# A decoder layer on one core: in the attention stage, TensorE's chunk of values moves behind a unit's three turns

## The chip, the cores and the metric

The kernel runs on one core of one Trainium2 chip. The metric is the device time of one execution, in microseconds. Three executions of the kernel before took 828.38, 827.15 and 824.09 us, median 827.15 us. A fourth was recorded by the hardware profiler and is the one that every row below comes from.

## What is computed

The reference is one decoder layer with three parts, each followed by a residual and a layer normalisation: a gated delta rule attention, an attention with two branches (self and cross), and a mixture of experts. The change touches the second part only. Cut to what matters there (batch and reshapes left out):

```python
q  = _ln(_fp8_linear_pertensor(ln_out, wq, ...), qln_w, qln_b)       # per head of 128
k  = _ln(_fp8_linear_pertensor(ln_out, wk, ...), kln_w, kln_b)
v  = _fp8_linear_pertensor(ln_out, wv, ...)
core = _gqa(q, k, v)                     # softmax(q k^T / sqrt(128)) v
qx = _ln(_fp8_linear_pertensor(ln_out, wqx, ...), qxln_w, qxln_b)
kx, vx = split(cond @ w_kv_x.T); kx = _ln(kx, kxln_w, kxln_b)
xout = _gqa(qx, kx, vx)
catq = _div_clamp_fp8(concat([core, xout]), proj_smooth)
return (catq @ wproj.T) * (proj_in_scale * proj_w_scale)
```

## The kernel before

The second part is `stage23` up to about 650 us of the span. Its 1024 tokens are cut into eight tiles of 128, and each tile into four units: units 0 and 1 of a tile are the self attention, 2 and 3 the cross attention, each with eight query heads and four key heads. There are 32 units in a row, numbered n = 0 to 31. Every engine runs the same skewed sequence (`skewed_units`, L1616): step n works on three neighbours, `l` = n-1, `n`, and `m` = n+1. Steps 0 to 7 and 24 to 30 are written out, 8 to 23 are a loop. Each engine executes its own instructions in the order in which they are written, and semaphores join them.

What the engines do in step n:

- TensorE (PE), `unit` at L2005: `scores(n)` (L1957, 32 small matmuls), `turn_p(l)` (L1967, transposes of the probabilities), `chunk(m, 1)` and `chunk(m, 2)` (L1932: the second half of the queries into bank pjB, the keys into pjC), `project(n-2)` (L1984, eight matmuls of the output projection), `chunk(m, 3)` (the values into bank vb), `values(l)` (L1977, probabilities times values), `turn(m, 0)` to `turn(m, 2)` (L1946, transposes of the normalised queries and keys back into pjA, pjB, pjC) and `chunk(m+1, 0)` (the first half of the next unit's queries into pjA). A chunk is four matmuls of 512 columns, or six for keys and values of a cross unit.
- ScalarE (ACT), `unit` at L2176: `mean_square(m, 0)` (L2146, four squares with a sum), `copy_p(l)` (L2196), `mean_square(m, 1)`, `mean_square(m, 2)`, the exponential (L2185), at times one weight cast (L2208), `affine(m, 0)` to `affine(m, 2)` (L2160, out of the turned banks into qT and kT), and `copy_v(m)` (L2166, bank vb into V).
- GpSimd (POOL), `unit` at L2301: three times `inv_dev` (L2289 and L2290, an add and a power, giving `rq`), then the product of probabilities and reciprocal sums (L2308).
- VectorE (DVE), `unit` at L2418: `spread(n)` (L2392, L2394, out of the scores), `scale(m, 0)` to `scale(m, 2)` (L2380, bank times `rq` into `qn`), `add_part` (L2440), at times `tile_sums`, then `inv_sum(n)` (L2399, L2401), `quant_values(l)` (L2409 and five steps of rounding, L404 to L408), at times `tile_out` and `up_low` (L2466). In the first steps it also quantises the next tile's inputs.

The waits that matter: `turn(m, c)` waits for `scale(m, c)`, which waits for `inv_dev(m, c)`, which waits for `mean_square(m, c)`, which waits for `chunk(m, c)`. `scores(n)` waits for `affine(n, 2)`. `chunk(m, 3)` waits for `copy_v(n)`, `copy_v(m)` for `chunk(m, 3)`, `values(l)` for `copy_p(l)` and `copy_v(l)`, and `project` for the rounding of unit n-2.

Of the kernel before, what the change touches and what calls it, by code (L numbers as in the profile page):

```python
# [1648 lines left out]
def due(n):  # L1649

    if n is None or n.reg is None and not 2 <= n.off < UN * NT - 1 or (n.off - 2) % SPAN != SPAN - 1:
        return None
    return n.before(2)
# [56 lines left out]
def stage23(nc, io, X, cut, ew, out):  # L1710

    with ExitStack() as ctx:
# [141 lines left out]
        def chunk_bank(c):  # L1854

            return pj[c] if c < 3 else vb

        def is_self(u):
            return u < UN // 2
# [15 lines left out]
        with nc.Block() as block:  # L1875
# [30 lines left out]
            def _(pe):  # L1906
                def chunk(n, c):

                    u = n.off % UN
                    if c == 3:  # L1910
                        v_used.wait(pe, n.before(), 1)
                    else:
                        tq_used.wait(pe, n.before(), c + 1)
                    if n.reg is None and n.off == 2 and c == 2:
                        cut.wait_low(pe, EARLY + 1)
                    if n.reg is None and c == 0 and n.off % UN == 0 and n.off <= 2 * UN:
                        pe.wait_ge(s_xq, n.off // UN + 1 if n.off < 2 * UN else NT)
                    tile = tile_of(n)
                    if is_self(u):
                        s = (0, 0, 2, 3)[c]  # L1920
                        terms = [(xq[:, bass.ds(tile, 1), s, k, :].rearrange("p a n -> p (a n)"), w[:, u, c, k, :])
                                 for k in range(KT) for w in (w2h, w2l)]
                    elif c < 2:
                        terms = [(xq[:, bass.ds(tile, 1), 1, k, :].rearrange("p a n -> p (a n)"), w[:, u, c, k, :])
                                 for k in range(KT) for w in (w2h, w2l)]
                    else:
                        tok = bass.ds(tile * P, P)
                        terms = [(x, w) for k in range(KT) for x, w in (
                            (ch_[:, k, tok], w2h[:, u, c, k, :]), (ch_[:, k, tok], w2l[:, u, c, k, :]),
                            (cl_[:, k, tok], w2h[:, u, c, k, :]))]  # L1930
                    for j, (x, w) in enumerate(terms):
                        i = pe.matmul(chunk_bank(c)[:], x, w, start=j == 0, stop=j == len(terms) - 1)  # L1932
                    i.then_inc((v_ready if c == 3 else q_ready).sem, 1)

                def tile_of(n):
                    return n.off // UN if n.reg is None else n.reg + n.off // UN

                def turn(n, c):

                    qn_done.wait(pe, n, c + 1)  # L1940
                    bank = pj[c]
                    for j in range(4):
                        dst = bank[:, j * P:(j + 1) * P]
                        if c < 2:
                            dst = bank[:, j // 2 * D:(j // 2 + 1) * D].rearrange("p (b h s) -> p h b s", b=2, h=2)[:, j % 2]
                        i = pe.transpose(dst, qn[:, c, j * P:(j + 1) * P], ident[:])  # L1946
                    i.then_inc(tq_ready.sem, 1)

                def scores(n):
                    tq_used.wait(pe, n, 3)  # L1950
                    sub_done.wait(pe, n.before(), 1)
                    q = n.parity
                    for g in range(4):
                        for b in range(2):
                            s = slice(b * T, (b + 1) * T)
                            for h in range(2):
                                i = pe.matmul(scb[h * T:(h + 1) * T, g * P + b * T:g * P + (b + 1) * T], qT[:, q, g, b, h, :],  # L1957
                                              kT[:, q, g, s], start=True, stop=True)
                    i.then_inc(sc_ready.sem, 1)

                def turn_p(n):
                    p_done.wait(pe, n, 1)
                    pt_used.wait(pe, n.before(), 1)
                    if due(n) is not None:
                        yt_done.wait(pe, part_of(n.before(2)), 1)
                    for g in range(4):
                        i = pe.transpose(ptb[:, g * P:(g + 1) * P], sc[:, n.parity, g * P:(g + 1) * P], ident[:])  # L1967
                    i.then_inc(pt_ready.sem, 1)

                def values(n):  # L1970
                    pt_used.wait(pe, n, 1)
                    v_used.wait(pe, n, 1)
                    y_done.wait(pe, n.before(), 1)
                    for g in range(4):
                        for b in range(2):
                            r = slice(b * T, (b + 1) * T)
                            i = pe.matmul(pv[b][:, g * P:(g + 1) * P], V[r, n.parity, g * P:(g + 1) * P],  # L1977
                                          PT[r, g * P:(g + 1) * P], start=True, stop=True)
                    i.then_inc(pv_ready.sem, 1)
# [7 lines left out]
                def project(k, l):  # L1987
                    cat_done.wait(pe, k, 1)
                    pt_used.wait(pe, l, 1)
                    end = (k.off % UN + 1) * NH2 // UN  # L1990
                    if k.reg is None and k.off < UN:
                        pe.wait_ge(cut.high_done, cut.high_count(cut.chunks("wp")[end // 4 - 1]))
                    products(end - NH2 // PARTS, end)
# [13 lines left out]
                def unit(l, n, m, te):  # L2007
                    if n is not None:
                        scores(n)
                    if l is not None:  # L2010
                        turn_p(l)
                    if m is not None:
                        chunk(m, 1)
                        chunk(m, 2)
                        if due(n) is not None:
                            project(due(n), l)
                        chunk(m, 3)
                    if l is not None:
                        values(l)
                    if m is not None:  # L2020
                        turn(m, 0)
                        turn(m, 1)
                        turn(m, 2)
                    if m is not None and (m.reg is not None or m.off + 1 < UN * NT):
                        chunk(m.after(), 0)

                skewed_units(pe, ahead, unit)

                def x_turn(t):
# [632 lines left out]
```

## Time and profile before

| | |
|---|---|
| three timed executions | 828.38, 827.15, 824.09 us |
| the profiled execution | 823.14 us, of which the span is 821.4 us |
| PE matmul busy | 715.3 us, 87% of the span |
| DVE busy | 664.8 us, 81% |
| ACT busy | 515.0 us, 63% |
| POOL busy | 391.8 us, 48% |
| `scores(0)` to `scores(31)` on PE | 330.91 to 642.98 us |

Busy time is the union of an engine's instructions as the profiler recorded them. Matmuls are pipelined and their ends are modelled, so a matmul's recorded length overlaps the start of the next one, and it is safer to read PE from the starts of its groups. In a row of the timeline the first number is the start in the span, the second the time to the end, and a bracket gives the idle time of the engine ahead of it with what ended it.

### The profile page before, as it was taken

The numbers are of one execution on the slowest core, as the hardware profiler recorded it, in microseconds if no ns is written. First come the engines' busy times: TensorE is split into PE (matmuls) and PEld (weight loads), VectorE is DVE, ScalarE is ACT, GpSimd is POOL, SyncE is SP. The second block draws the span as 40 slices with busy tenths as digits, with TensorE's granted clock in tenths as the row PEclk, the third lists the DMA queues.
The fourth block names the chain that finished last, engine by engine and source line by source line (L and its number), as shares of the span: only waits on it lengthen the run. The fifth ranks groups of instructions, "written<-read, shape, count | busy, mean of one in ns | idle before, by whom it ended". The sixth has DMA issues, their size and how long they took to land.

```text
span 821.4 us, 19233 instructions
## 1 busy us (share of the span) xinstructions
PE 715.3 (87%) x6981; PEld 480.8 (59%) x6981; DVE 664.8 (81%) x1276; ACT 515.0 (63%) x1531; POOL 391.8 (48%) x432
## 2 busy tenths in 40 slices
PE   3699977888889975787799999999999779999996
PEld 1255555566675842454466666666666547777775
DVE  4979899699897986899999999989999984544443
ACT  4489866757157894786677878777878522423231
POOL 1854445346534578766645555555556651000000
PEclk9989999999777999899999999999999999999999
DMA  6021101410583411322300000000003000000000
GB/s 217 3 72 19 43 11 20 101 24 14 124 266 79 130 28 51 104 88 88 142 1 2 1 0 0 0 0 0 1 2 111 1 1 1 14 9 6 6 7 14
DMA packets 59271, 36.98 MB, mean 45 GB/s; under 512 B 41184, under 2 KB 50240, under 8 KB 59200
## 3 DMA queue, kind: packets, MB, share of 16 engines
q1 hardware_dynamic: 59200, 36.03, 15.6%
q8 instruction: 45, 0.74, 0.4%
q14 instruction: 26, 0.21, 0.1%
HBM read 30.99 MB, written 5.03 MB: 44 GB/s over the span
## 4 chain that ended last, share of the span: by engine, by line
PE 34%; DVE 14%; ACT 7%; issue 4%; POOL 2%; DVEq 0%; ACTq 0%; POOLq 0%
PE scb L1957 3%; PE pv L1977 3%; PE vb L1932 3%; PE ptb L1984 3%; PE pjC L1932 3%; ACT qT L2160 3%; PE ptb L2084 3%; PE scb L2084 3%; PE pjB L1932 2%; ACT kT L2160 2%; PE pjA L2059 2%; PE pjC L2059 2%; PE vb L2059 2%; PE pjB L2059 2%; PE ptb L1967 2%
## 5 line engine op out<-in xcount | busy, mean ns | idle before, releaser
L2290 POOL TENSOR_TENSOR rq<-rq,mhalf 128x4 f32<-128x4 f32 x96 | 110.8, 1154 | 7.5
L1232 POOL TENSOR_TENSOR acc<-acc,far 128x488 f32<-128x488 f32 x54 | 57.9, 1073 | 84.3 <-DVE acc L1397 84.3
L1397 DVE SCALAR_TENSOR_TENSOR acc<-ring,cw,acc 128x504 f32<-128x504 f32 x108 | 79.1, 734 | 9.8 <-ACT far L1024 8.6
L2308 POOL TENSOR_TENSOR sc<-sc,rc 128x512 f32<-128x512 f32 x32 | 33.3, 1042 | 77.4 <-DVE rc L2401 77.4
L727 PE MATMUL ring<-region 128*128 128x512 f16 (+1 forms) x156 | 51.1, 342 | 20.8 <-DVE acc L1397 14.9
L1023 ACT ACTIVATE acc<-ring,cw 128x512 f32<-128x512 f32 x54 | 36.9, 683 | 39.1 <-PE ring L729 38.0
L2338 POOL TENSOR_TENSOR gs_xq<-gs_xq,spare 128x1 f32<-128x1 f32 x8 | 1.5, 190 | 123.3 <-DVE gs_xq L2550 123.3
L728 PE MATMUL ring<-region 128*128 128x512 f16 (+1 forms) x156 | 51.1, 341 | 0.0
L729 PE MATMUL ring<-region 128*128 128x512 f16 (+1 forms) x156 | 50.9, 341 | 0.0
L2160 ACT ACTIVATE qT<-pjA,prm 128x512 f32<-128x512 f32 x32 | 24.9, 777 | 39.0 <-PE pjA L1946 39.0
L1957 PEld LDWEIGHTS scb<-kT,qT 128*64 128x64 f32 x1024 | 33.2, 140 | 24.7 <-ACT kT L2160 21.2
L2245 ACT ACTIVATE gs_xq<-pjA 128x352 f32<-128x352 f32 x24 | 11.1, 464 | 57.9 <-PE pjC L2059 57.9
L2531 DVE SCALAR_TENSOR_TENSOR region<-pjC,gs_xq 128x176 f32<-128x176 f32 (+1 forms) x40 | 16.0, 433 | 37.1 <-ACT gs_xq L2245 36.7
L1957 PE MATMUL scb<-kT,qT 128*64 128x64 f32 x1024 | 37.7, 228 | 8.8 <-ACT kT L2160 7.8
L2289 POOL TENSOR_TENSOR rq<-ms,epsw 128x4 f32<-128x4 f32 x96 | 25.1, 262 | 41.6 <-ACT sq L2146 41.4
L1446 DVE TENSOR_TENSOR gs_xq<-gs_xq,Yt 128x31 f32<-128x31 f32 (+15 forms) x93 | 41.6, 447 | 2.1
L1442 DVE TENSOR_TENSOR Yt<-gs_xq,Ue 128x31 f32<-128x31 f32 (+15 forms) x93 | 40.2, 433 | 2.1
L2531 DVE SCALAR_TENSOR_TENSOR region<-vb,gs_xq 128x176 f32<-128x176 f32 (+1 forms) x40 | 16.1, 433 | 31.7 <-ACT gs_xq L2245 31.6
L2245 ACT ACTIVATE gs_xq<-pjB 128x352 f32<-128x352 f32 x24 | 11.1, 463 | 46.6 <-PE vb L2059 46.6
L2409 DVE TENSOR_TENSOR cat<-pv,rsm 128x512 bf16<-128x512 f32 x64 | 39.7, 662 | 0.0
L1977 PEld LDWEIGHTS pv<-PT,V 64*128 64x128 f32 x512 | 31.1, 187 | 13.9 <-issue 13.0
L2146 ACT ACTIVATE sq<-pjB 128x128 f32<-128x128 f32 x128 | 33.9, 288 | 8.3 <-PE pjB L1932 8.3
(365 smaller groups left out, 2289.3 us busy)
## 6 DMA issues: line engine op xcount, KB each, us to landing
region<-in_w SPq DMA_DIRECT2D x8, 512.0 KB, 4.7
region<-in_wproj SPq DMA_DIRECT2D x8, 512.0 KB, 4.0
region<-in_wu SPq DMA_DIRECT2D x4, 704.0 KB, 6.3
gs_xq<-in_w SPq DMA_DIRECT2D x4, 640.0 KB, 5.5
kq<-in_w SPq DMA_DIRECT2D x4, 512.0 KB, 7.1
region<-in_wd SPq DMA_DIRECT2D x4, 512.0 KB, 5.6
ud_dram<-region SPq DMA_DIRECT2D x48, 32.0 KB, 1.7
Ue<-ud_dram SPq DMA_DIRECT2D x3, 512.0 KB, 3.6
```

The costliest lines, as they stand in the source:

```text
L727: pe.matmul(out, stat_h, mov_h, start=start, stop=False)
L728: pe.matmul(out, stat_h, mov_l, start=False, stop=False)
L729: return pe.matmul(out, stat_l, mov_h, start=False, stop=stop)
L1232: pool.tensor_tensor(a[:, :, 3:], a[:, :, 3:], f[:, :, 0:T - 3], ALU.add).then_inc(summed, 1)
L1397: i = v.scalar_tensor_tensor(dst, src, cw[:, c, 3 - tap:4 - tap], dst, ALU.mult, ALU.add)
L1932: i = pe.matmul(chunk_bank(c)[:], x, w, start=j == 0, stop=j == len(terms) - 1)
L1957: i = pe.matmul(scb[h * T:(h + 1) * T, g * P + b * T:g * P + (b + 1) * T], qT[:, q, g, b, h, :], kT[:, q, g, s], start=True, stop=True)
L1977: i = pe.matmul(pv[b][:, g * P:(g + 1) * P], V[r, n.parity, g * P:(g + 1) * P], PT[r, g * P:(g + 1) * P], start=True, stop=True)
L2059: i = pe.matmul(bank[:, 0:FC], a[:, k, tok], wu[:, c, l, k, w0:w0 + FC], start=k == 0 and j == 0, stop=k == KT - 1 and j == 2)
L2084: i = pe.matmul(yb[t.parity][:, 0:D], a[:, q, c], w[:, b, :], start=b == 0 and x == 0, stop=b == NB3 - 1 and x == 2)
L2160: act.activation(dst, pj[c][:], ACT.Identity, bias=lnp[:, 2 * j + 1:2 * j + 2], scale=lnp[:, 2 * j:2 * j + 1]).then_inc(tq_used.sem, 1)
L2290: pool.tensor_tensor(rq[:, c], rq[:, c], mhalf[:], ALU.pow).then_inc(rq_done.sem, 1)
```

## The change

In step n, `chunk(m, 3)` no longer stands between the output projection and `values(l)`. It is issued after `turn(m, 2)` and ahead of `chunk(m+1, 0)`. Nothing is added or removed, on any engine, and no wait is changed. `ahead`, which prepares unit 0, is left as it is.

```diff
@@ -2014,13 +2014,13 @@
                         chunk(m, 2)
                         if due(n) is not None:
                             project(due(n), l)
-                        chunk(m, 3)
                     if l is not None:
                         values(l)
                     if m is not None:
                         turn(m, 0)
                         turn(m, 1)
                         turn(m, 2)
+                        chunk(m, 3)
                     if m is not None and (m.reg is not None or m.off + 1 < UN * NT):
                         chunk(m.after(), 0)
```

## Rows read from the trace of the kernel before

**Rows 1.** Busy time by stretch: start:end, length, then PE, PEld, DVE, ACT, POOL.

```profile
416.00:642.00 226.00, 218.57 (x2117) 144.07 (x2114) 209.99 (x392) 174.08 (x722) 128.81 (x179) 1.00 0.04 11
```

**Rows 2.** Waits, 416 to 642 us: total us, times, longest us.

```profile
DVE qn L2380 <- POOL rq L2290: 8.4, 19, 0.6
PE scb L1957 <- ACT kT L2160: 6.5, 23, 0.4
```

**Rows 3.** Timeline of PE, step 11, whose m = 12 is self.

```profile
451.96 1.15 PE L1957 MATMUL scb<-kT,qT 128*64 128x64 f32 x32 [0.20 <-ACT kT L2160]
453.04 0.66 PE L1967 MATMUL ptb<-identity,sc 128*128 128x128 f32 x4
453.53 1.03 PE L1932 MATMUL pjB<-region,gs_xq 128*128 128x512 f16 x4
...
455.26 1.04 PE L1984 MATMUL ptb<-wp,cat 128*128 128x256 f16 x8
456.13 1.03 PE L1932 MATMUL vb<-region,gs_xq 128*128 128x512 f16 x4
457.09 1.16 PE L1977 MATMUL pv<-PT,V 64*128 64x128 f32 x16
458.18 0.66 PE L1946 MATMUL pjA<-identity,qn 128*128 128x128 f32 x4
...
459.13 0.66 PE L1946 MATMUL pjC<-identity,qn 128*128 128x128 f32 x4
459.71 1.04 PE L1932 MATMUL pjA<-region,gs_xq 128*128 128x512 f16 x4
461.12 1.15 PE L1957 MATMUL scb<-kT,qT 128*64 128x64 f32 x32 [0.38 <-ACT kT L2160]
```

**Rows 4.** Timelines of ACT, POOL and DVE in the same step.

```profile
454.59 0.28 ACT L2146 ACTIVATE sq<-pjB 128x128 f32<-128x128 f32 x1 [0.27 <-PE pjB L1932]
...
460.22 0.77 ACT L2160 ACTIVATE kT<-pjC,prm 128x512 f32<-128x512 f32 x1
...
454.09 1.46 POOL L2290 TENSOR_TENSOR rq<-rq,mhalf 128x4 f32<-128x4 f32 x1
...
456.09 1.01 POOL L2290 TENSOR_TENSOR rq<-rq,mhalf 128x4 f32<-128x4 f32 x1
...
457.34 1.01 POOL L2290 TENSOR_TENSOR rq<-rq,mhalf 128x4 f32<-128x4 f32 x1
...
458.38 0.69 DVE L2380 TENSOR_TENSOR qn<-pjC,rq 128x512 f32<-128x512 f32 x1 [0.38 <-POOL rq L2290]
```

**Rows 5.** Timelines of PE and DVE, steps 9 and 10 (m cross).

```profile
440.07 0.60 PE L1946 MATMUL pjC<-identity,qn 128*128 128x128 f32 x4
442.00 1.15 PE L1957 MATMUL scb<-kT,qT 128*64 128x64 f32 x32 [0.30 <-ACT kT L2160]
450.02 0.60 PE L1946 MATMUL pjC<-identity,qn 128*128 128x128 f32 x4
...
438.52 0.69 DVE L2380 TENSOR_TENSOR qn<-pjC,rq 128x512 f32<-128x512 f32 x1 [0.32 <-POOL rq L2290]
448.65 0.68 DVE L2380 TENSOR_TENSOR qn<-pjC,rq 128x512 f32<-128x512 f32 x1
```

**Rows 6.** The chain that ended last: start, us, a cross unit's chunk of values.

```profile
436.83 1.30 PE vb L1932 x6
```

**Rows 7.** Timelines of PE, DVE and POOL, end of step 4 (m = 5).

```profile
386.11 0.66 PE L1946 MATMUL pjA<-identity,qn 128*128 128x128 f32 x4 [1.63 <-DVE qn L2380]
388.98 1.15 PE L1957 MATMUL scb<-kT,qT 128*64 128x64 f32 x32
...
386.57 0.68 DVE L2380 TENSOR_TENSOR qn<-pjC,rq 128x512 f32<-128x512 f32 x1
...
384.52 1.01 POOL L2290 TENSOR_TENSOR rq<-rq,mhalf 128x4 f32<-128x4 f32 x1
```

## The prediction

> **What bounds the kernel now.** I read the busy time by stretch first, then the waits of the attention stage, then one step after another in the timelines of the four engines. The stage runs from scores(0) to scores(31), 312 of the 821 us, and falls into two regimes.
>
> From about 416 us on, PE is recorded busy for 218.57 of 226 us at a granted clock of 1.00, and DVE for 209.99 [rows 1]. PE looks like the bound, and its one visible wait is that of the scores for the turned keys: 23 times, 6.5 us in total [rows 2]. This invites a wrong reading, that only these 6.5 us can move. The second wait of [rows 2] is the one that counts: 19 times DVE waited for the inverse deviations before it could normalise (8.4 us), and what it waited for is ahead of PE's third turn. I follow it in step 11, with all times counted from the start S of its scores at 451.96 [rows 3]. Chunk 1 starts at S+1.57. Its squares start on ACT at S+2.63; POOL's power on the queries' second half runs from S+4.13, and that on the keys from S+5.38 to S+6.39; DVE normalises the keys from S+6.42 to S+7.11 [rows 4]. PE's third turn starts at S+7.17 [rows 3], 0.06 us after that. So PE came to its third turn just when the keys did: the work between chunk 1 and the third turn (chunk 2, projection, chunk 3, values, two turns) is exactly long enough to cover a chain through ACT, POOL and DVE that no reordering of PE behind chunk 1 shortens. From the third turn to the next scores it then takes 1.99 us (459.13 to 461.12), of which 0.38 us is the wait for kT [rows 3, 4].
>
> Before about 416 us (steps 0 to 6) DVE has the inputs of the next tile to round as well and is the bound. PE's turns wait for it: 1.63 us ahead of the turns of step 4 [rows 7]. PE has time to spare there.
>
> **The change, step by step.** Each step is the sum of two lengths: scores to third turn, and third turn to next scores.
>
> Scores to third turn, self step. Without chunk 3, values(l) and the turns could come 0.96 us earlier (456.13 to 457.09) [rows 3]. The first turn does: it could start at S+5.26, and its queries are ready near then. The third can't: the keys are not normalised before S+7.11. It stays at S+7.17, and PE idles for what the chunk used to cover, about 0.9 us. Nothing is gained in this length.
>
> Third turn to next scores, self step. A turn followed by f16 work with nothing to wait for takes 0.49 us (453.04 to 453.53), a chunk of four 0.87 (455.26 to 456.13 is one of eight half-size matmuls, the same work), and a chunk followed by f32 work 0.96 [rows 3]. So the new length is 0.49 + 0.87 + 0.96 = 2.32 us in place of 1.99. The wait for kT is gone: the key affine starts 1.09 us after the third turn now (459.13 to 460.22), because two other affines stand ahead of it; these will run during PE's wait. It takes 0.77 us [rows 4], so behind a turn of 0.49 and with a quarter of a microsecond to notice it (my estimate) it ends some 1.5 us after the turn's start, 0.8 before the scores want it. What is late next is PE itself. Step 11 becomes 7.17 + 2.32 = 9.49 for 9.16: **+0.33 us**. In steps 12, 16 and 20 of the same form DVE's start on the keys lies 0.17 us later behind S, and three others have a shorter step now, so I take +0.4 for the 11 self steps from 8 to 29: +4.4 us.
>
> Cross steps. PE has two more matmuls each in chunks 2 and 3, and its third turn starts at S+8.01 in step 9 (440.07, S = 432.06 by subtracting the 9.94 of the step from 442.00) and 8.02 in step 10, while the keys are ready at S+7.15 and S+7.33 [rows 5]. So here taking the 1.30 us of chunk 3 [rows 6] out does bring the turn forward, by 0.8 and 0.65 us, until the keys stop it at about S+7.2 and S+7.35. Behind it come 0.49 + 1.30 + 0.96 = 2.75 us. The steps become 9.95 and 10.10 for 9.94 and 9.96. Over 11 cross steps I take +0.06 each: +0.7 us. The largest part of 1.30 is paid back by the earlier turn and the wait for kT of 0.30 [rows 5].
>
> Steps 0 to 6. DVE is the bound, PE is shifted against it. Before, the first turn to the next scores took 2.87 us (386.11 to 388.98) [rows 7]; after, it is 1.20 for two turns + 2.32 = 3.52, or 3.95 ahead of a cross unit's scores: 0.65 or 1.1 us later for the same DVE. POOL was done with the keys at 385.53 and DVE took them at 386.57 [rows 7], 1.04 us of slack, so this costs about 0.1 in all while DVE sets the pace. It is paid once, when the bound changes to PE at step 7, whose scores follow a cross unit's chunk: +1.1 us.
>
> Step 30 and the end. Its chunk 3 would now fill the long wait of scores(31) for kT. But DVE then runs without a gap from the keys of step 30 on through the end of the stage, and the scores wait in its queue. I count no gain.
>
> Waits moved with the chunk. copy_v(m) on ACT waits for chunk 3 and now sits behind it; queued behind copy_v is mean_square(m+1, 0). Chunk 3 ends 0.49 + 0.87 = 1.36 us (cross 1.79) after the third turn's start, the affine at about 1.5. So in self steps ACT isn't held, and in cross steps it is held some 0.5 us, and the copy still ends before the chunk that mean_square needs can be read: nothing. values(l) starts earlier, with V copied a step ago; DVE's rounding comes no earlier, since it stands behind the keys in DVE's queue. projection: its rounded values are ready earlier relative to S when steps get longer. No DMA and no SP instruction is moved.
>
> Sum: 4.4 + 0.7 + 1.1 = **+6.2 us**. The profiled execution took 823.14 (span 821.4), so its own time becomes 829.3. The three timed runs have a median of 827.15, four us higher; all four average 825.7. I forecast 832.0, which is 825.7 plus 6.2. Bounds: if a switch between f16 and f32 costs nothing at the two new places (0.1 each) and the keys come as early behind S as in step 11 everywhere, +3; if both switches cost 0.1 more and the cross steps wait to S+7.35, +10.6. From 825.7 that is 829 to 836.
>
> **A rule against this.** The trace shows one visible gap on PE, the scores' 6.5 us, and it ends with ACT's key affine behind the turns [rows 2]. The Trainium skill, Perfetto Trace Analysis, section Optimization Strategy, says to find the gaps of the engine that counts, see what ends them, and make those dependencies start sooner. Read so, the edit is right, since it puts the turns ahead of a chunk. By that rule the sum would be minus 6.5, by mine plus 6.2.
>
> **The rivals.** (A) *Faster, the other side.* The turns really start 0.96 us sooner and the chunk fills the scores' wait. Price: up to 23 waits, minus 6.5 us, 819 to 820. It decides if the keys are normalised by about S+6.2 rather than S+7.11. For it: cross steps have 0.7 to 0.86 us of spare there [rows 5], and the last step's wait. Against: POOL's two powers and DVE, back to back up to the third turn [rows 4]. Chance 0.08.
>
> (B) *No difference that can be told.* A measurement of this kernel can tell some 0.5%, 4.1 us. Self steps lose only 0.15 and cross steps gain 0.1, since DVE's rounding now lies earlier behind S and POOL's chain shortens by 0.2; with the 1.1 of the start this gives +2 to +3, 828 to 829. Against: both powers of the chain already take 1.01 us, the shortest in the stage. Chance 0.24.
>
> (C) *Slower by more.* DVE's work shifts against POOL's. POOL's power takes 1.46 us where DVE is rounding and 1.01 where it isn't [rows 4]; if one power of the chain took 1.46 in each of 22 steps, 0.45 x 22 = 9.9 us more, 842. The Trainium skill, SBUF — State Buffer, section SBUF: two separate sides, has the two engines share one pair of ports as an exclusive lock held for a whole instruction, which fits the two lengths. Against: the rounding ends earlier behind S after the change, away from the two powers. With it goes ACT being held by copy_v, 0.3 x 22 = 6.6 more, 839. Chance 0.1.
>
> (D) PE's clock falls in the new idle time. Against: it stood through waits of 1.63 us [rows 7] and the new ones are under 1. Inside C's chance.
>
> **How the numbers follow.** Forecast +3 to +11: 0.58; A 0.08; B 0.24; C and D 0.1. The range from 826 to 839 leaves out A, the low end of B and most of C, 2 in 10. Slower by over 0.5% (above 831.3, by ratio): the forecast and C, 0.68. Within: B, 0.24. Faster: 0.08.
>
> **What would show it.** In the changed profile: PE's wait for kT ahead of the scores gone; in its place a wait of about 0.8 to 0.9 us ahead of the third turn for DVE's keys in self steps; S to third turn still 7.2 to 7.35; step lengths near 9.5 and 10.0; steps 0 to 6 as long as before. Wrong if the third turn comes by S+6.6, or if POOL's powers of queries and keys change length.

## The result and the profile after

The first four executions of the changed kernel took 829.89 to 839.74 us, median 835.8 us, against a median of 826.37 us for four of the kernel before: a ratio of 1.0111, 95% interval 1.0076 to 1.0145. Two later sets gave 1.0079 and 1.0115. The change is slower by about 1%: the three sets have medians 9.4, 7.7 and 8.9 us over the kernel before. The profiled execution took 831.89 us with a span of 830.1 us, 8.7 us more than before.

The same stretch as in [rows 1], 416 to 642 us, and PE's and DVE's waits in it (total us, times, longest us), in the changed kernel:

```profile
416.00:642.00 226.00, 214.97 (x2102) 142.16 (x2101) 204.31 (x381) 177.66 (x712) 126.76 (x173) 1.00 0.03 11
```

```profile
PE pjC L1946 <- DVE qn L2380: 9.2, 18, 0.6
PE pjA L1946 <- DVE qn L2380: 1.6, 5, 0.3
...
DVE qn L2380 <- POOL rq L2290: 10.7, 25, 0.7
```

The scores' wait for kT [rows 2] is gone from the list. In its place stands a wait of the third turn for the normalised keys, and PE and DVE are both less busy than before in the same 226 us.

Step 11 again, which answers to [rows 3 and 4]: PE's timeline, then DVE, POOL and ACT.

```profile
455.04 1.15 PE L1957 MATMUL scb<-kT,qT 128*64 128x64 f32 x32
...
459.31 1.16 PE L1977 MATMUL pv<-PT,V 64*128 64x128 f32 x16
460.40 0.66 PE L1946 MATMUL pjA<-identity,qn 128*128 128x128 f32 x4
460.96 0.66 PE L1946 MATMUL pjB<-identity,qn 128*128 128x128 f32 x4
462.22 0.66 PE L1946 MATMUL pjC<-identity,qn 128*128 128x128 f32 x4 [0.60 <-DVE qn L2380]
462.71 1.03 PE L1932 MATMUL vb<-region,gs_xq 128*128 128x512 f16 x4
463.57 1.03 PE L1932 MATMUL pjA<-region,gs_xq 128*128 128x512 f16 x4
```

```profile
460.22 0.68 DVE L2380 TENSOR_TENSOR qn<-pjB,rq 128x512 f32<-128x512 f32 x1
461.47 0.69 DVE L2380 TENSOR_TENSOR qn<-pjC,rq 128x512 f32<-128x512 f32 x1 [0.56 <-POOL rq L2290]
...
460.43 1.01 POOL L2290 TENSOR_TENSOR rq<-rq,mhalf 128x4 f32<-128x4 f32 x1
...
462.91 0.78 ACT L2160 ACTIVATE kT<-pjC,prm 128x512 f32<-128x512 f32 x1 [0.37 <-PE pjC L1946]
```

The second turn starts 0.56 us after the first; then PE runs out of work. The wait ahead of the third turn is recorded as 0.60 us, counted from the modelled end of the second. By the starts, the third turn stands 1.26 us behind the second, where it stood 0.46 behind it before, so the idle time is about 0.8 us. The third turn starts at S+7.18, before it was S+7.17. POOL ends the keys' power at S+6.40 and DVE takes it at S+6.43, to within 0.01 us as in [rows 4]. The chunk starts 0.49 us after the turn, the next chunk 0.86 later, and the next scores at 464.53: a step of 9.49 us for 9.16.

One step of each form and the last, read from the starts of the scores and of the third turn in both traces:

| step (its m) | length before | after | scores to third turn before | after |
|---|---|---|---|---|
| 11 (self) | 9.16 | 9.49 | 7.17 | 7.18 |
| 12 (self) | 9.14 | 9.65 | 7.35 | 7.34 |
| 13 (cross) | 9.95 | 9.97 | 8.02 | 7.22 |
| 14 (cross) | 9.95 | 10.11 | 8.02 | 7.36 |
| 30 (cross, last) | 9.95 | 9.25 | 8.02 | 7.37 |

Where the 8.7 us of the span come from, by the starts of scores in the two traces:

| stretch | before | after | difference |
|---|---|---|---|
| start to scores(0), ahead of the first moved chunk's effect | 330.91 | 331.97 | +1.1 |
| scores(0) to scores(8) | 92.06 | 93.33 | +1.3 |
| scores(8) to scores(30) | 210.06 | 215.41 | +5.35 |
| step 30 | 9.95 | 9.25 | -0.7 |
| scores(31) to the end | 178.42 | 180.14 | +1.7 |

The first row varies between 329.8 and 337.4 us over the profiles of all the variants below, so it is not a result of the change. The last varies too, between 178.4 and 181.1.

The first steps look different in another way. Twelve-microsecond stretches of the changed kernel (columns as in rows 1; the third number from the right is the granted clock):

```profile
344.00:356.00 12.00, 9.47 (x88) 5.86 (x89) 11.66 (x20) 9.12 (x34) 7.69 (x11) 1.00 0.30 90
356.00:368.00 12.00, 10.03 (x62) 5.92 (x62) 11.62 (x20) 8.13 (x32) 7.98 (x11) 0.86 0.28 87
368.00:380.00 12.00, 10.45 (x123) 7.10 (x122) 11.46 (x20) 10.71 (x36) 7.27 (x12) 1.00 0.62 210
380.00:392.00 12.00, 8.71 (x55) 5.75 (x53) 11.59 (x21) 8.03 (x32) 8.21 (x11) 0.86 0.01 2
392.00:404.00 12.00, 10.17 (x88) 6.82 (x88) 11.61 (x22) 8.81 (x32) 7.24 (x11) 0.86 0.66 240
```

And two turns of step 4, to be set beside [rows 7]:

```profile
387.44 1.11 PE L1946 MATMUL pjA<-identity,qn 128*128 128x128 f32 x4 [2.49 <-DVE qn L2380]
388.34 1.06 PE L1946 MATMUL pjB<-identity,qn 128*128 128x128 f32 x4
```

In the kernel before, all six stretches from 344 to 416 us had a clock of 1.00. Here the clock is down to its lower level, 1.2 GHz, for part of three of these five. PE waited 2.49 us ahead of step 4's turns where it had waited 1.63, since the chunk no longer covers 0.9 of it, and the transposes behind that wait take 1.06 to 1.11 us in place of 0.66.

### The profile page after: what moved, and what is told of

It reads as the page before. It is cut to its first block, busy times and chain, and to the rows that moved or that the text cites. A ratio compares the mean times of both kernels' runs of the same rounds, so it can differ in the third digit from the quotient of the medians.

```text
span 830.1 us, 19233 instructions
## 1 busy us (share of the span) xinstructions
PE 728.3 (88%) x6981; PEld 486.7 (59%) x6981; DVE 662.5 (80%) x1276; ACT 523.2 (63%) x1531; POOL 389.8 (47%) x432
## 4 chain that ended last, share of the span: by engine, by line
PE 31%; DVE 17%; POOL 6%; issue 4%; ACT 3%; DVEq 0%; POOLq 0%; ACTq 0%
POOL rq L2290 4%; DVE qn L2380 3%; PE ptb L2084 3%; PE vb L1932 3%; PE scb L1957 3%; PE scb L2084 3%; PE pjA L1932 2%; PE pjB L1932 2%; PE pjA L2059 2%; PE pjC L2059 2%; PE pjC L1946 2%; ACT sq L2146 2%; DVE cat L2409 2%; PE vb L2059 2%; PE pjB L2059 2%
## 5 line engine op out<-in xcount | busy, mean ns | idle before, releaser
L727 PE MATMUL ring<-region 128*128 128x512 f16 (+1 forms) x156 | 53.5, 356 | 16.9 <-DVE acc L1397 11.8
L728 PE MATMUL ring<-region 128*128 128x512 f16 (+1 forms) x156 | 53.8, 357 | 0.0
L729 PE MATMUL ring<-region 128*128 128x512 f16 (+1 forms) x156 | 53.5, 355 | 0.0
L1446 DVE TENSOR_TENSOR gs_xq<-gs_xq,Yt 128x31 f32<-128x31 f32 (+15 forms) x93 | 43.4, 467 | 2.1
L1442 DVE TENSOR_TENSOR Yt<-gs_xq,Ue 128x31 f32<-128x31 f32 (+15 forms) x93 | 38.4, 412 | 2.1
L2146 ACT ACTIVATE sq<-pjA 128x128 f32<-128x128 f32 x128 | 33.6, 278 | 9.1 <-PE pjA L1932 9.1
L1977 PE MATMUL pv<-PT,V 64*128 64x128 f32 x512 | 37.2, 285 | 0.7 <-ACT PT L2196 0.7
L727 PEld LDWEIGHTS ring<-region 128*128 128x128 f16 x156 | 17.4, 112 | 33.7 <-issue 20.8
```

What stands on the lines that cost most here:

```text
L727: pe.matmul(out, stat_h, mov_h, start=start, stop=False)
L728: pe.matmul(out, stat_h, mov_l, start=False, stop=False)
L729: return pe.matmul(out, stat_l, mov_h, start=False, stop=stop)
L2146: i = act.activation(sq[:, c, h], pj[c][:, h * P:(h + 1) * P], ACT.Square, scale=P ** -0.5, accum_out=ms[:, c, h:h + 1])
```

## The experiments

Every variant was timed in five rounds beside the kernel before. The second column of the tables here is always read from the variant's own trace.

**The change again**, twice, without an edit.

> The changed kernel again. Theory (the keys' chain holds the third turn, PE idles ahead of it): steps 8 to 29 add up to 5.3 us more than before, 9.49 to 9.65 in self and 9.97 to 10.12 in cross steps, and the time is 7 to 9 us above before. Rival (PE's clock, granted at half in the new idle time, makes most of it): in some executions 8 us more than that, with a mean granted clock of 0.94 rather than 0.95, and the lost time lies in stretches whose clock is under 1.

> The changed kernel once more, beside the one with the doubled chunk, for a comparison on the same chip: 7 to 9 us over before, half-speed turns in some of steps 1 to 6.

Measured: ratios 1.0079 (1.0052 to 1.0107; medians 834.37 and 826.69 us) and 1.0115 (1.0081 to 1.0148; 834.58 and 825.69). Scores(8) to scores(30) took 215.55 and 215.52 us, for 215.41 in the first profile: this part is the same to 0.15 us every time. Scores(0) to scores(8) took 95.67 and 94.17 us, for 93.33. The extra is in the first steps, whose lengths scatter (14.21, 11.39, 11.98, 13.83, 11.43, 13.30 us for steps 1 to 6). The expected two groups of executions 8 us apart did not come back: the twelve of the second set lie between 829.94 and 836.84 us. Within the set the time goes with the mean granted clock over the span: the shortest, 829.94 us, had 0.961 and the longest, 836.84 us, 0.949.

**For self units alone, and for cross units alone.**

```diff
-                        chunk(m, 3)          # ahead of values(l)
+                        if not is_self(m.off % UN):
+                            chunk(m, 3)
...
+                        if is_self(m.off % UN):
+                            chunk(m, 3)      # behind turn(m, 2)
```

> The chunk of values stands behind the turns only for self units; cross units as before. Theory: self steps 9.49 to 9.65 for 9.16 on the mean, so 11 x 0.4 = +4.4 us, cross steps unchanged at 9.95, no late exit at step 7 since its scores follow a cross unit: +4 to +5 us. If the clock is the cause, as much as the whole change, +8, or what share of half-clock stretches is left.

> The chunk of values stands behind the turns only for cross units; self units as before. Theory: cross steps 9.97 and 10.12 for 9.95, so +1.1 us over 11 steps, and +1.1 once at the exit from the DVE-bound steps: +2 to +3 us, self steps unchanged at 9.16. If the clock is the cause: half or more of +8.

Measured: self alone 1.0053 (1.0025 to 1.0082), cross alone 1.0032 (1.0004 to 1.0060), medians 4.1 and 3.0 us over before. Where the chunk moved the steps are as in the whole change, and where it did not they are as before: with self alone 9.50 and 9.66 in self steps and 9.95 in cross steps, scores(8) to scores(30) 214.57 us (+4.5); with cross alone 9.96 and 10.12 in cross steps and 9.14 to 9.17 in the self steps of the loop, 211.03 us (+1.0). The third turn of step 11 in the first variant (its scores at 451.73). It stands at S+7.18 again; the recorded wait is shorter because the second turn comes at S+6.11 there, for S+5.92 in the whole change:

```profile
457.84 0.66 PE L1946 MATMUL pjB<-identity,qn 128*128 128x128 f32 x4
458.91 0.66 PE L1946 MATMUL pjC<-identity,qn 128*128 128x128 f32 x4 [0.41 <-DVE qn L2383]
459.40 1.03 PE L1932 MATMUL vb<-region,gs_xq 128*128 128x512 f16 x4
```

The two parts add up to the whole in the steady steps, 4.5 + 1.0 for 5.4. Four fifths come from self units, whose chunk was the exact cover of the keys' chain; a cross unit had 0.7 to 0.8 us to spare. The late exit, when the bound changes from DVE to PE at step 7, belongs to cross units, as predicted: from the keys of step 6 to those of step 7 (DVE's starts) it took 8.85 us with self alone and 9.91 with cross alone, for 8.83 before and 9.90 in the first profile of the change.

**The chain itself, made shorter.** GpSimd's add ahead of the power is left out, in the kernel before and in the changed one. The power is then taken of the mean square without the small constant: that part of the computation is missing in both.

```diff
-                    pc(pool.tensor_tensor(rq[:, c], ms[:, c], epsw[:, j:j + 1].broadcast_to([P, 4]), ALU.add))
-                    pool.tensor_tensor(rq[:, c], rq[:, c], mhalf[:], ALU.pow).then_inc(rq_done.sem, 1)
+                    pool.tensor_tensor(rq[:, c], ms[:, c], mhalf[:], ALU.pow).then_inc(rq_done.sem, 1)
```

> The kernel before, with GpSimd's add of the small constant left out of the inverse deviations (the power is taken of the mean square itself), so that the chain from chunk 1 to the normalised keys is two adds, some 0.56 us, shorter. Theory: before the change PE's own work reaches the third turn at S+7.17 in any case, so the shorter chain gives nearly nothing: scores(8) to scores(30) 209 to 210 us for 210.06, time within 1 us of before. Rival (the chain also holds the kernel before): 0.3 to 0.5 a step, 205 or less.

> The changed kernel with the same add left out. Theory: here the chain holds the third turn, so what leaves it leaves the step: self steps 9.49 to about 8.95, cross steps 9.97 to 9.45 and 10.12 to about 9.8 (VectorE's own work then sets it), scores(8) to scores(30) 205 to 207 us for 215.4, 8 to 10 us faster than the changed kernel and 0 to 2 faster than before. Rival (the chunk itself in its new place costs the time): it stays at 215, 7 us over before.

Measured in scores(8) to scores(30): the kernel before 210.06 to 209.66 us, the changed one 215.41 to 208.21 us. The same edit is worth 0.4 us in one and 7.2 us in the other. The timed ratios to the kernel before are 0.9980 (0.9957 to 1.0004) and 0.9978 (0.9954 to 1.0002): without the add, the change costs nothing in total that can be told. In the traces that is a sum of two: the steady steps are 1.45 us shorter with the change than without it, and from the keys of step 0 to those of step 7 it takes 83.55 us for 82.25, 1.3 more. Step 11 of the changed kernel without the add, PE and then DVE (the step's scores at 458.32, the next at 467.30):

```profile
464.24 0.66 PE L1946 MATMUL pjB<-identity,qn 128*128 128x128 f32 x4
464.99 0.66 PE L1946 MATMUL pjC<-identity,qn 128*128 128x128 f32 x4
465.48 1.03 PE L1932 MATMUL vb<-region,gs_xq 128*128 128x512 f16 x4
...
464.24 0.69 DVE L2379 TENSOR_TENSOR qn<-pjC,rq 128x512 f32<-128x512 f32 x1
```

The third turn is at S+6.67 for S+7.18, and the step takes 8.98 for 9.49: what left the chain left the step. In the kernel before, the keys also came 0.5 us earlier (S+5.93 for S+6.42) and the third turn stayed at S+7.16, held by PE's own work. This was the test that could have gone the other way for the chunk as such, and it didn't. My number was too good, 205 to 207 us expected. The second cross step of each tile kept its 10.12 us, with the keys at S+6.64 as in the changed kernel: in step 14 DVE works without a recorded idle time from the rounding of the values to the keys, and the chain through POOL isn't what it waits for.

**The change from unit 8 on alone.** Steps 0 to 6 keep the old order.

```diff
+                        if m.reg is None and m.off < 2 * UN:
+                            chunk(m, 3)      # ahead of values(l)
...
-                        chunk(m, 3)          # behind turn(m, 2)
+                        if not (m.reg is None and m.off < 2 * UN):
+                            chunk(m, 3)
```

> The change from unit 8 on alone; units 1 to 7, whose steps VectorE bounds, keep the order of before. Theory: steps 0 to 6 as before with PE's clock at full, no late exit, so scores(0) to scores(8) 92.0 us for 93.3 and 95.7 in the two profiles of the change, and 5.3 us in the rest: 5 to 6 us over before, 2 to 3 under the change. If the first steps have no part: as much as the change, 7 to 9.

Measured: 1.0051 (1.0032 to 1.0071), median 830.26 us for 825.97, 4.3 us over where 5 to 6 were expected. Scores(0) to scores(8) took 92.74 us for the 92.0 expected, all of the excess in step 0, whose order is that of before; scores(8) to scores(30) took 215.55 us, and the nine executions lie within 3.1 us of each other. All six stretches from 344 to 416 us are at a clock of 1.00, among them this one:

```profile
380.00:392.00 12.00, 8.78 (x88) 5.70 (x87) 11.62 (x20) 8.79 (x34) 8.26 (x11) 1.00 0.01 2
```

So the steady steps are worth 4 to 5 us, and the first steps the other 2.3 to 5 (the change stood at 1.0079 to 1.0115). These were timed on different chips, and the interval of the smallest of the three ratios of the change (1.0052 to 1.0107) overlaps this one. The late exit explains 1.1 of the difference.

**The chunk issued twice in the first steps**, to shorten PE's idle time there without changing what waits for what.

```diff
+                        if m.reg is None and m.off < 2 * UN:
+                            chunk(m, 3, again=True)   # where it stood; no signal, overwritten
...
                         chunk(m, 3)                   # behind turn(m, 2)
```

> The changed kernel, with the matmuls of chunk 3 issued twice in steps 0 to 6: once where they stood before the change, with no signal and overwritten later, and once behind the turns. PE then works through part of its idle time there. Theory (PE's clock falls in the longer wait ahead of the turns, and the falls cost some of the 2.3 us that the first eight steps lose): no half-speed turns in steps 1 to 6, scores(0) to scores(8) 93.2 us, with the late exit of 1.1 still in it, time between the change and the change from unit 8 on: 6 to 7 us over before. If the clock costs nothing there: as the change, 7 to 9 over.

Measured: 1.0084 (1.0053 to 1.0114), median 831.87 us, beside 834.58 us for the change in the same set. The direction is the expected one, but the intervals overlap, so it is not shown. Scores(0) to scores(8) took 93.36 us for the 93.2 expected. Nor did the run do all that was expected of it: the wait ahead of step 4's turns is back at 1.63 us, and the clock still fell behind it once:

```profile
389.06 0.66 PE L1947 MATMUL pjA<-identity,qn 128*128 128x128 f32 x4 [1.63 <-DVE qn L2383]
...
391.01 1.91 PE L1932 MATMUL vb<-region,gs_xq 128*128 128x512 f16 x4
```

The same place, behind the same 1.63 us, is slow in two of the six profiles with the kernel's old order there: in one of two of the mixed version below, whose rows these are, and in the kernel before without the add. It is fast in the kernel before, in the one with the change from unit 8 on, with cross alone and in the other profile of the mixed version.

```profile
390.39 0.66 PE L1946 MATMUL pjA<-identity,qn 128*128 128x128 f32 x4 [1.63 <-DVE qn L2383]
...
392.22 1.91 PE L1932 MATMUL pjA<-region,gs_xq 128*128 128x512 f16 x4
```

So the clock can fall with the old order too. With the change it fell in three or four of steps 0 to 6 in every profile; with the old order in none (the kernel before, the change from unit 8 on), one (each profile of the mixed version) or two (the kernel before without the add). The low clock at scores(0), where the stage begins in every profile, is not counted.

**The chunk between the second and the third turn**, where PE idles in the changed kernel.

```diff
                         turn(m, 0)
                         turn(m, 1)
+                        chunk(m, 3)
                         turn(m, 2)
-                        chunk(m, 3)
```

> The chunk of values stands between the second and the third turn, where PE idles for the keys in the changed kernel. Theory: it fills that wait. Self: values and two turns end at S+6.2 to 6.5, the chunk at 7.4, the third turn at 7.4, next scores when kT is ready, 1.5 later: 8.9 to 9.0 for 9.16. Cross: chunk to S+8.0, third turn 8.1, scores 9.6 for 9.95. Sum -0.2 x 11 - 0.35 x 11 = -6, plus some 0.5 at the exit: 5 us faster than before, 14 faster than the change. Rival (the new wait behind it, kT, takes all of it, as the affine starts only after the third turn): 0 to -2.

Measured: 1.0008 (0.9980 to 1.0035), no gain where 5 us were expected. Three of four steps came out as expected, 8.91 and 9.05 (self) and 9.51 (first cross). The second cross step took 10.48 to 10.52 us instead of 9.6, so scores(8) to scores(30) is 208.38 us, 1.7 less than before; and from the keys of step 0 to those of step 7 it took 84.80 us for 82.18, which takes that gain back. The timeline of step 10 (its scores at 442.33), PE and then DVE:

```profile
448.99 0.66 PE L1946 MATMUL pjA<-identity,qn 128*128 128x128 f32 x4 [0.79 <-DVE qn L2380]
449.59 0.66 PE L1946 MATMUL pjB<-identity,qn 128*128 128x128 f32 x4
450.08 0.59 PE L1932 MATMUL vb<-region,ctxh 128*128 128x512 f16 x2
...
451.38 0.60 PE L1946 MATMUL pjC<-identity,qn 128*128 128x128 f32 x4
...
446.93 0.68 DVE L2392 TENSOR_REDUCE mx<-scb 128x8 f32<-128x512 f32 x1
...
449.45 0.69 DVE L2380 TENSOR_TENSOR qn<-pjC,rq 128x512 f32<-128x512 f32 x1
```

In this step DVE also finishes the previous tile (0.41 us) and casts a weight (0.88 us), so it comes to the scores only at S+4.60, and all three turns are late. PE waits 0.79 us ahead of the first turn, where the chunk could have stood, and then does the chunk ahead of a third turn whose keys were ready at 450.14. This order was not tried with the chunk ahead of the first turn.

**The mixed version** takes this order for three units of a tile and the old one for the fourth, and the old one for units 1 to 7.

```diff
+                        if m.reg is None and m.off < 2 * UN or m.off % UN == 3:
+                            chunk(m, 3)      # ahead of values(l)
...
                         turn(m, 1)
+                        if not (m.reg is None and m.off < 2 * UN or m.off % UN == 3):
+                            chunk(m, 3)
                         turn(m, 2)
```

> The chunk of values between the second and third turn for units from 8 on, but as before for units 1 to 7 and for the last unit of each tile, where VectorE is late. Theory: self steps 8.91 and 9.05, first cross step 9.5, second 9.95 with its turns covered again: 37.4 a tile for 38.2, scores(8) to scores(30) 206 us for 210.06, 4 to 5 us faster than before (0.5 to 0.6 per cent). Rival (VectorE's 35 us a tile and its late start after the shorter step hold the second cross step at 10.5 wherever the chunk stands): 208, 2 us faster.

> The version with the chunk between the second and third turn for three of a tile's four units, a second time, to narrow its interval: scores(8) to scores(30) 207.2 us as before, 2 to 3 us faster than before. If that gain was chance in the timed runs, the ratio comes out at 1.000.

Measured: 0.9977 (0.9952 to 1.0002) and 0.9982 (0.9956 to 1.0008), medians 823.31 and 823.95 us. Scores(8) to scores(30) took 207.16 us in both traces, 2.9 us less than before, where 4 were expected. The traces show the gain in the steady steps; neither timed comparison alone tells it from none. The fourth unit's step is back at 9.95, but the one behind it now takes 9.33 in place of 9.17, and the first cross step 9.64 in place of the 9.51 of the version above. That DVE's work, rather than PE's order, is what is left to shorten here is my reading; no run tests it.

## Why the prediction was right, and where it wasn't

**Steady steps: right.** The third turn's place behind the scores did not move in self steps (7.17 expected and 7.18 found, +0.33 expected and found in step 11), and moved 0.8 and 0.66 us in cross steps, to S+7.22 and S+7.36. The length behind it was put at 2.32 and 2.75 us; it is 2.31 and 2.75. The 22 steps were put at 4.4 + 0.7 = 5.1 us and cost 5.35; the cross steps' part was a little small, 1.0 with cross units alone. The idle time ahead of the third turn was put at 0.8 to 0.9 us and is 0.8 by the starts. That the chain through ACT, POOL and DVE causes it was argued before and is shown by the pair of runs without the add: 0.4 us against 7.2. Rival A, the faster one, fell with it, and so did the sum of minus 6.5 us by the advice of the Trainium skill (Perfetto Trace Analysis, section Optimization Strategy) as I had read it. Rival B, no difference that can be told, fell by the steps' lengths: self steps lost 0.33 to 0.51 us, not 0.15, and cross steps gained nothing. The gap that the trace named on PE was the scores' wait (6.5 us in all); closing it opened a larger one, ahead of the third turn (9.2 us), that had been just covered. ACT's copy of the values did wait for the moved chunk in these steps, 11 times and 4.9 us in all, and that cost nothing, as expected.

**The late exit: right in the first and third profiles.** In the first, DVE normalised the keys of step 7 2.40 us later than before by the span's clock, and those of step 6 1.33 us later: 1.07 us for 1.1. The third has the same 1.09, the second 2.36, of which more below.

**The first seven steps: wrong.** The prediction said that they would be as long as before and cost 0.1 us, and it dismissed rival D because PE's clock stood through waits of 1.63 us and "the new ones are under 1". That compared the wrong places: the new waits are under 1 us in the steady steps, but in the steps that DVE bounds the chunk's 0.9 us is added to a wait that was there, 1.63 to 2.49. The clock fell in three or four of them. As long as DVE has its next work ready a slow PE costs nothing: in the first profile DVE's keys follow each other in 12.4 us in steps 3 to 5 as before. It costs where PE or ACT is needed. At the end of step 0, ACT's copy of the values waits for the chunk, and behind it stands the context's cast for which DVE waits. The rows of ACT in the first profile of the change; in the kernel before the cast began at 340.84:

```profile
341.39 0.60 ACT L2166 ACTIVATE V<-vb 128x512 f32<-128x512 f32 x1 [0.93 <-PE vb L1932]
...
342.37 1.99 ACT L327 ACTIVATE ctxh<-region 128x1024 f16<-128x1024 f32 x2
```

I had put the moved wait of copy_v at nothing, having looked at the steady steps alone. Between the keys of step 0 and those of step 1 this made 12.88 us of 12.21. But the copy's wait alone does not do it. The chunk ran at the lower clock here, 1.91 us for 1.03:

```profile
339.44 1.91 PE L1932 MATMUL vb<-region,gs_xq 128*128 128x512 f16 x4
```

In the second profile of the change it took 1.03 us, the copy did not wait, and the same stretch took 12.30.

The start of the stage scatters, so the first steps are best measured on DVE, which sets their pace: from the start of the keys of step 0, ahead of the first moved chunk, to that of step 7, and on to that of step 30.

| profile | keys 0 to keys 7 | keys 0 to keys 30 |
|---|---|---|
| before | 82.18 | 302.02 |
| the change | 84.16 | 309.26 |
| the change, second profile | 85.64 | 310.89 |
| the change, third profile | 84.06 | 309.27 |
| self alone | 82.32 | 306.60 |
| cross alone | 84.23 | 304.64 |
| the change from unit 8 on | 82.21 | 307.45 |
| the chunk twice in steps 0 to 6 | 83.36 | 308.56 |

The first seven steps cost 1.9 to 3.5 us in place of my 1.2. The exit is 1.1 of that in each. The rest, 0.9, 2.4 and 0.8 us, stands in stretches behind a low clock: steps 0 and 2 in the first and third profiles (0.5 to 0.7 and 0.2 us), steps 1 and 6 in the second (1.0, and 1.3 at the exit, where the keys of step 7 come 11.19 us after those of step 6). The falls in steps 4 and 5, with turns as slow, cost nothing, and with self alone two falls in steps 3 and 4 leave the sum at 82.32. With cross alone a fall in step 1 is followed by a loss of 1.0 us and one in step 5 by none. So the term that was wrong is the 0.1 us for steps 0 to 6, and what stands in its place is the lower clock in steps where DVE or ACT then waits for PE. That is read from where the lost time lies in five profiles; no run held the clock up and left all else as it was. The one that doubled the chunk came nearest: 1.2 us over before in this measure, almost all of it the exit, with one fall, in step 4.

With this the sum is 1.9 to 3.5 for the first steps and 5.3 to 5.4 for the steady ones, 7.2 to 8.9 us from keys 0 to keys 30, for the 6.2 forecast and the 7.7 to 9.4 us between the medians.

**Rival C** did not occur: POOL's powers of the chain took 1.01 us as before. **Rival D** did, in the first steps.

**Step 30 and the end.** No gain was counted, since DVE's queue holds the stage's end; step 30 was 0.7 us shorter and the end later by 1.7. From the keys of step 30 to the end it took 182.8 us for 181.7. This 1.1 us can't be told from scatter: over the profiles of all variants the same stretch took 181.0 to 183.9 us.

## What to carry to other kernels

An engine's order can be a cover. Before moving a piece of work to close a visible wait, look at what the piece stands in front of, and measure the chain that runs beside it from the last shared point: where the piece's length equals the chain's remainder, moving it opens a wait as long as itself, and only part comes back at the other end. The piece belongs in the place where the chain leaves the engine idle, and that place can differ between steps. And do it for each regime: where another engine is the bound, removing cover costs little directly but makes one idle time longer, and here the clock fell behind the longer one more often.

## What the runs showed that I had not expected

In each profile of the change PE's clock fell behind waits of 1.7 to 2.5 us in the steps that DVE bounds. The length of the wait did not decide it alone: the clock stood through one of 2.50 us (step 3 of the second profile of the change) and one of 2.22 us (step 1 of the kernel before), and with the old order it fell behind 1.63 us in two profiles of six. Behind a fall a turn took 1.06 us for 0.66 and a chunk of four up to 1.91 for 1.03. The falls in steps 3 to 5 cost nothing, as DVE set the pace there.

Over the twelve executions of the changed kernel in one set the time went with the mean granted clock, 829.94 us at 0.961 and 836.84 at 0.949. That spread is nearly as large as the whole effect studied, so the lengths of steps in the traces told the variants apart better than single times did.
